# Job dealing by VectorE time in attention, and stores of rotated queries and keys issued by GpSimd

**Trace summary.** One profiled execution on the slowest core, in us unless ns is written; L12 is line 12 of the kernel. 1 busy time (PEld: TensorE's weight loads), 2 busy tenths in 40 slices (PEclk: granted clock), 3 DMA queues, 4 the chain that ended last, 5 costly groups with the idle time before them and its releaser, 6 DMA issues. The chain is left out here.

```text
span 6033.2 us, 152703 instructions
## 1 busy us (share of the span) xinstructions
PE 5399.2 (89%) x63724; PEld 2979.9 (49%) x63724; DVE 3882.6 (64%) x7180; ACT 2751.7 (46%) x5442; POOL 872.4 (14%) x667
## 2 busy tenths in 40 slices
PE   6599999999996886999999999978997998957889
PEld 3245545555553553355555545535655555624445
DVE  5698989989892225889898989932243662234422
ACT  1057777777773212477777777741221111111211
POOL 2497920000000113000000000000132000021100
PEclk9789999999997998799999999988999999978889
DMA  5412210110102215100101010012101011056610
GB/s 180 141 54 81 69 47 22 30 30 23 33 6 79 70 51 163 32 26 27 31 22 33 19 33 24 15 54 83 48 18 51 25 37 49 24 101 121 119 58 28
DMA packets 302544, 325.59 MB, mean 54 GB/s; under 512 B 91729, under 2 KB 264017, under 8 KB 293201
## 3 DMA queue, kind: packets, MB, share of 16 engines
q1 hardware_dynamic: 264528, 276.31, 16.3%
q0 software_dynamic: 4064, 25.18, 1.2%
q10 hardware_dynamic: 33312, 14.95, 1.2%
HBM read 204.43 MB, written 111.42 MB: 52 GB/s over the span
## 5 line engine op out<-in xcount | busy, mean ns | idle before, releaser
L395 DVE TENSOR_REDUCE a_piece_max<-a_first_ps 128x1 f32<-128x512 f32 (+3 forms) x4608 | 2673.9, 638 | 335.7 <-PE a_first_ps L279 194.7
L355 ACT ACTIVATE a_exps<-a_second_ps 128x512 f32<-128x512 f32 (+3 forms) x4608 | 2262.0, 566 | 987.2 <-PE a_second_ps L259 587.4
L259 PE MATMUL a_first_ps<-a_k_rows,a_q_rows 96*32 96x512 bf16 (+3 forms) x18432 | 1868.6, 372 | 122.0 <-DMA a_v_cols<-v_cols 97.9
L259 PE MATMUL a_second_ps<-a_q_rows,a_k_rows 98*32 98x512 bf16 (+3 forms) x18432 | 1843.1, 363 | 10.8 <-ACT a_exps L355 10.7
L303 PE MATMUL a_acc_ps<-a_exps,a_v_cols 128*32 128x512 f32 (+3 forms) x9216 | 1202.0, 557 | 0.5 <-ACT a_exps L355 0.5
L259 PEld LDWEIGHTS a_second_ps<-a_q_rows,a_k_rows 98*32 98x32 bf16 x18432 | 684.5, 96 | 673.0 <-ACT a_exps L355 283.5
L259 PEld LDWEIGHTS a_first_ps<-a_k_rows,a_q_rows 96*32 96x32 bf16 x18432 | 643.9, 96 | 669.2 <-DVE a_piece_max L395 314.3
L1074 PE MATMUL f_up_ps<-f_xt,f_wi 128*128 128x512 f32 x896 | 411.0, 602 | 6.9 <-DMA f_bias_out<-in_L_ffn_down_bias_dram 6.9
L928 POOL MEMSET m_spread<- 16x256 f32 x2 | 0.6, 301 | 2712.1 <-POOLq L2275 2712.1
L1085 PE MATMUL f_y_ps<-f_wd,f_act_t 128*128 128x256 f32 x1792 | 392.1, 379 | 0.0
L303 PEld LDWEIGHTS a_acc_ps<-a_exps,a_v_cols 128*32 128x32 f32 x9216 | 329.5, 110 | 100.4 <-issue 1.0
(11 more groups left out here) (227 smaller groups left out, 4754.0 us busy)
## 6 DMA issues: line engine op xcount, KB each, us to landing
v_cols<-p_v_tiles SPq DMA_DIRECT2D x16, 1024.0 KB, 7.0
a_v_cols<-v_cols SPq DMA_DIRECT2D x32, 512.0 KB
f_raw<-x SPq DMA_DIRECT2D x32, 512.0 KB, 4.5
q_parts<-p_parts SPq DMA_DIRECT2D x32, 384.0 KB, 2.7
k_parts<-p_parts SPq DMA_DIRECT2D x32, 384.0 KB, 2.6
a_q_rows<-q_parts SPq DMA_DIRECT2D x32, 384.0 KB
a_k_rows<-k_parts SPq DMA_DIRECT2D x32, 384.0 KB
x<-f_y SPq DMA_DIRECT2D x24, 512.0 KB, 3.2
```

Source lines behind the costliest of these rows:

```text
L259: done = pe.matmul(out[c:c + 32], left[:, c:c + 32], right, start=start, stop=stop, tile_position=(0, c))
L355: nc.scalar.activation(exps[:, t % NE, start:BANK], second_ps[:, t % NS, start:BANK], ACT.Exp, scale=HD ** -0.5).then_inc(exp_ready, 1)
L395: nc.vector.reduce_max(piece_max[:, qt, piece:piece + 1], first_ps[:, slot, 0:width], AX.X).then_inc(first_read, 1)
```

**Starting point.**

- median of 3 runs: 6028.73 us (6027.31 to 6029.26)
- profiled execution: 6035.04 us, span 6033.2 us
- granted TensorE clock, mean: 0.944
- TensorE busy: 5399.2 us (89%)
- VectorE busy: 3882.6 us (64%)
- ScalarE busy: 2751.7 us (46%)
- GpSimd busy: 872.4 us (14%)

**Task.**

```python
# causal attention, twice (the first one with rotary Q and K)
scores = jnp.einsum('bhqd,bhkd->bhqk', Q, K) / jnp.sqrt(jnp.float32(d_k))
scores = jnp.where(causal, scores, -jnp.inf)
attn = jax.nn.softmax(scores, axis=-1)
out = jnp.einsum('bhqk,bhkd->bhqd', attn, V)
...
# attention over heads: each token attends among its own 16 heads
q = x @ Wq + bq
kv_latent = x @ Wdown + bdown
kv = kv_latent @ Wup + bup
k, v = jnp.split(kv, 2, axis=-1)
q = apply_rope(q)
k = apply_rope(k)
att = jnp.einsum('bthd,btgd->bthg', q, k) / jnp.sqrt(jnp.float32(Dh))
att = jax.nn.softmax(att, axis=-1)
out = jnp.einsum('bthg,btgd->bthd', att, v)
return out.reshape(B, T, D) @ Wout + bout
```

**Change tried.** The list `columns`, by which the first-pass jobs are placed, counts 140 for every job beside its columns and 280 for a turn, where it counted the columns alone. In the attention over heads the stores of rotated queries and keys are issued by GpSimd right behind the addition that makes them; they have a semaphore for each parity of chunk and buffer. SyncE no longer issues or waits for them in order, and waits for their semaphores only ahead of the loads of queries and keys.

```diff
--- before.py
+++ after.py
@@ -145,8 +145,9 @@
...
     LEAD = 23.5
-    columns = [0 if job[0] == "turn" else job[2] for job in jobs]
+    columns = [2 * 140 if job[0] == "turn" else 140 + job[2] for job in jobs]
     begun = [sum(columns[:j]) / sum(columns) * R - LEAD for j in range(J)]
     ahead = sum(t < 0 for t in begun)
     ready = sum(j < ahead for j in turns)
@@ -1652,7 +1653,7 @@
         w_loaded, constants_set, partners_made = st.sem("w_loaded"), st.sem("constants_set"), st.sem("partners_made")
         unit_ready = st.sem("unit_ready")
         read = {"act": st.sem("unit_read_act"), "dve": st.sem("unit_read_dve")}
-        rotation_made, rotation_stored = st.sem("rotation_made"), [st.sem("rotation_stored0"), st.sem("rotation_stored1")]
+        rotation_made, rotation_stored = st.sem("rotation_made"), [[st.sem(f"rotation_stored{n}{b}") for b in range(2)] for n in range(2)]
         values_stored = [st.sem("values_stored0"), st.sem("values_stored1")]
         qk_loaded, values_loaded = [st.sem(f"qk_loaded{i}") for i in range(2)], [st.sem(f"values_loaded{i}") for i in range(2)]
         scores_ready, max_made, shifted, exp_made = st.sem("scores_ready"), st.sem("max_made"), st.sem("shifted"), st.sem("exp_made")
@@ -1731,16 +1732,9 @@
                     sp.wait_ge(y_stored[n % 2], n // 2 * DMA)
                 sp.dma_start(y[:, n % 2], by_chunk(x)[n]).then_inc(x_in_y[n % 2], DMA)
 
-            def store_rotated(n, r):
-                done = 4 * n + r
-                m = r % 2
-                sp.wait_ge(rotation_made, done + 1)
-                sp.dma_start((k_dram, q_dram)[r // 2][m * P:(m + 1) * P, n * CHUNK:(n + 1) * CHUNK],
-                             rotated[:, done % 2, :]).then_inc(rotation_stored[done % 2], DMA)
-
             def load_queries_keys(n):
                 for b in range(2):
-                    sp.wait_ge(rotation_stored[b], (n + 1) * 2 * DMA)
+                    sp.wait_ge(rotation_stored[n % 2][b], (n // 2 + 1) * 2 * DMA)
                 if n:
                     sp.wait_ge(scores_ready, n * BLOCKS)
                 for i in range(TOKENS):
@@ -1782,11 +1776,9 @@
                     load_results(it - 1)
                 if 0 <= it < CHUNKS:
                     load_residual(it)
-                if it + 2 < CHUNKS:
-                    for r in range(4):
-                        store_rotated(it + 2, r)
                 if 0 <= it + 1 < CHUNKS:
                     load_queries_keys(it + 1)
+                if 0 <= it + 1 < CHUNKS:
                     load_values(it + 1)
                 if 2 <= it + 4 < CHUNKS:
                     load_raw(it + 4)
@@ -1815,9 +1807,15 @@
                 done = 4 * n + r
                 b = done % 2
                 pool.wait_ge(read["dve"], count[ROTATED[r] + "_partner", n][1])
-                if done >= 2:
-                    pool.wait_ge(rotation_stored[b], done // 2 * DMA)
+                if r >= 2:
+                    pool.wait_ge(rotation_stored[n % 2][b], (n // 2 * 2 + 1) * DMA)
+                elif n:
+                    pool.wait_ge(rotation_stored[(n - 1) % 2][b], ((n - 1) // 2 + 1) * 2 * DMA)
                 pool.tensor_tensor(rotated[:, b], rot_a[:, b], rot_b[:, b], ALU.add).then_inc(rotation_made, 1)
+                pool.wait_ge(rotation_made, done + 1)
+                m = r % 2
+                pool.dma_start((k_dram, q_dram)[r // 2][m * P:(m + 1) * P, n * CHUNK:(n + 1) * CHUNK],
+                               rotated[:, b, :]).then_inc(rotation_stored[n % 2][b], DMA)
 
             def add_bias(n):
                 pool.wait_ge(x_in_y[n % 2], (n // 2 + 1) * DMA)
```

**Effect.** Faster: a run takes 1.6% less time than it did.

The changed kernel took 5931.45 us (median of 4 runs, 5927.13 to 5937.09), beside 6028.99 us for the kernel before: a ratio of 0.9839, 95% interval 0.9822 to 0.9856. That is 97.5 us less, where 70 us less was predicted; the predicted range, 5925 to 5990 us, holds the time.

The account below looks back on a forecast made before the run. SyncE's stores ahead of loads kept TensorE waiting for keys in the attention over heads; the raw input would limit next. 6028.7 less 58 (stores) and 12 (dealing) gave about 5959 us, range 5925 to 5990.

Parts of the forecast that it names:

- first step: Attention over heads: stores on GpSimd let loads leave about 15 us earlier; chunks shorten about 9 us, 63 in all, 58 kept.
- denser traffic: Attention over heads: denser DMA traffic could hand back a little of the 63 us, so 58 us were kept.
- second term: Two causal attentions: dealing by columns overfills rounds; 5% of roughly 230 us of weight-load waits on maxima gained, 12 us.
- strongest counter-case: Two causal attentions: first-pass tiles land where second-pass work is late; 32 heads lose 2.2 us each (70 us), giving 6041 us.

**Why the prediction held, and why two of its terms were too small.**

**Main cause.** In the attention over heads SyncE issued the stores of rotated queries, which wait for rotations late in an iteration, ahead of the loads of the next queries and keys, whose buffer had been free for 15 us. At a chunk's start TensorE stood for the keys, 9.8 us in the chunk that was read and 68.1 us in all; 0.8 us of it are left. With only these stores moved to GpSimd the kernel took 0.9887 (0.9871 to 0.9904) of the time before, 68 us less, and the stage took 397.2 us, where it took 459 to 473 in four traces with the old order. Left on SyncE but with the loads of queries and keys ahead of the query stores, the kernel still took 54 us less: the order was the cause, for the most part, not the engine. The rest of the 97.5 us is the new dealing (140 counted for each first-pass job beside its columns, and 280 for a turn): 29 us (18 to 39) by itself.

**The mechanism of the first step was right.** The prediction said that the key wait would end, that the raw load (the next input, loaded behind the values, whose statistics VectorE takes ahead of a chunk's first maxima) would then limit the chunk, and that GpSimd would pay only the issue of a DMA. After the change, in the chunk that was read, the first scores wait for no load and VectorE waits 3.5 us for the raw input, and a store takes GpSimd 0.56 us to issue and 0.30 us of waiting for its own addition, which the free time between its additions takes up. That the chunk would shorten by 9 us was put down without a row that gives it; it came near the measured 9.9 us.

The Trainium skill, "DMA: Bandwidth & Descriptors", section "Issuing engines are not separate DMA queues", says that DMAs of several issuing engines run on the same 16 DMA engines and that starting them from several engines saves only the sequencer's time. The runs agree with it as far as they go: with all stores on SyncE in a better order 54 of the 68 us came.

**The size of that step was too small: 58 us were kept, 68 us (58 to 78) measured.** The prediction counted seven equal transitions between chunks of 9 us each, 63 us, and took off 5 us for denser traffic. Five of the seven are nearly of that size: from 50.7 to 40.7 us each between the two traces, 9.9 us, and 9.7 us on the mean of four traces with the old stage and two with the stores on GpSimd. The first transition gave about 16 us (51.3 to 53.8 us before, 36.2 after), and the end of the stage 5 to 7. The first gave more because the loads of the first chunk had also stood behind the stores of the second: the first load went out 74.7 us into the stage before, 63.9 with only the query stores put behind the loads on SyncE, and 54.3 after the change, and that transition took 53.8, 44.6 and 36.2 us (one trace each). The prediction read a chunk in the middle and did not price the first one apart.

Denser traffic took nothing that shows, although the DMA engines moved 151 GB/s in the five middle transitions where they had moved 121. The raw loads came a little faster, about 6 us from the start of the issue to the reader before (means of 5.7 to 6.7 us in four traces) and 5 us after. The sixteen loads of queries and keys no longer stand right ahead of them; with these loads moved ahead on SyncE alone it was 4.9 us, which fits that reason but does not single it out. TensorE was also granted more clock in the five middle transitions, 0.95 of full speed beside 0.87, and was busy 4 us less for the same matmuls; what share of the gain that is was not separated. The chunks took 48.8 to 53.8 us before, so a size read from one chunk's rows could not be sharper than a few microseconds.

**The second term was too small by nearly half: 12 us for the dealing, where about 22 were there by the stages and 29 (18 to 39) by the timing.** The causal attentions became about 11 us shorter each (the second 1628.0 before, 1616.4 after, and 1616.2 with the dealing alone). The prediction priced this as 5% of the time that weight loads of first scores wait for maxima. That share was a guess, and the wait was the wrong one to take: over 1500 us it was 136.7 us before and 140.2 after. No other wait is shown to be the one: ScalarE's wait for unmasked second-pass scores fell from 285.4 to 269.2 us, but that for masked ones rose from 175.5 to 188.3. The reason given, that about 150 ns of a maximum do not depend on its width, held: with 140 added to each maximum alone the second causal attention took 1617.6 us and the kernel 18 us less, and with only the turns weighed it took 1628.3 us and the kernel 0.9995 of before. Where in a head the old list had placed the jobs badly, and which wait that lengthened, stays open.

The Trainium skill, "VectorE: DVE Perf Modes", section "The TRN2 errata — SBUF-src ops pay a fixed extra latency per instruction", has 120 cycles beside one for each column at 0.96 GHz for an operand in PSUM: 125 ns fixed by its figures, an estimate of 658 and 258 ns for 512 and 128 columns. The trace had 682 and 282 ns, the same slope and 24 ns more; the measurement decides.

**The strongest counter-case did not come.** The prediction feared that the new dealing would cost each head 2.2 us; each head gained about 0.7 us instead (22 us over the 32 heads of the two attentions).

**What the traces alone would have misled about.** They also show 13 us less in the two merges of heads, whose code is unchanged. Over eight traces of kernels with that same code these stages took 87.8 to 95.1 and 87.5 to 96.5 us, and with the dealing alone the first merge took the longest of all, 95.1 us: scatter for the most part, not an effect.

**What to carry to other kernels.**

Where one engine issues stores that wait for late results and loads whose buffer is free early, compare in the timeline the moment when the buffer comes free with the moment of the first load; the gap, capped by the next wait behind it, bounds the gain of a round in the middle (here 15 us of gap and 9.9 us of gain), and the first and the last round are priced apart. Here reordering within the same engine got most of it, 54 of 68 us. Where work is dealt out beside a busy engine, try weighing it by that engine's measured time with its fixed part, as it paid here, and judge by the length of the stage, not by the wait that the weights were meant to cure.

**What the runs showed that was not expected.**

- Stages with unchanged code differ between executions by amounts as large as the second half of this change: the merges by 7 to 9 us each, the attention over heads with SyncE's stores by 14 us (459.0 to 473.0). The second causal attention, in which TensorE is busy for 1551 of 1628 us, stayed within about 1 us (1627.2 to 1628.3 in the four traces with the old dealing and the one with only the turns weighed). So a small gain is better read from a stage whose length does not scatter.
- In a pipeline over chunks the first transition gained 16 us and the later ones 9.7 each, from one and the same reordering.
- TensorE's granted clock in the attention over heads rose from 0.82 to 0.88 of full speed with the waits gone, and its busy time for the same 2760 matmuls fell from 335.9 to 327.4 us.
